# The floor under the sums of squares of q and k: VectorE before, GpSimd after

## The chip, the cores and the metric

The kernel runs on the eight cores of one Trainium2 chip. Each core takes half of one batch item and needs nothing from the others while it runs. The metric is the device time of the slowest core in microseconds (us); lower is better. Engine names in the profile are PE (TensorE matmul), PEld (TensorE weight load), DVE (VectorE), ACT (ScalarE), POOL (GpSimd) and SP (SyncE, which here issues the DMAs).

## The reference

The input is `x` of shape (4, 1024, 128). A linear attention block with normalizations comes first. Then come six layers of windowed attention with 16 heads of 64, each followed by a gated feed-forward block. What the change touches is the L2 normalization of q and k in the windowed attention:

```python
def l2norm(t):
    return t / jnp.maximum(jnp.linalg.norm(t, axis=-1, keepdims=True), 1e-12)

def attn_layer(x, Wqkv, qs, ksc, Wo):
    qkv = x @ Wqkv
    q, k, v = jnp.split(qkv, 3, -1)      # then into 16 heads of 64
    q = l2norm(q) * qs
    k = l2norm(k) * ksc
    ...                                  # rotary turn of q and k
    out = local_attention(q, k, v)       # windows of 32, softmax over 64 keys
    return out @ Wo
```

## The kernel before

A core holds five tiles of 128 tokens. The six layers are cut into units: one unit is one tile and one quad of heads (four heads), so 5 x 4 = 20 units make a layer and 120 the whole. The program is a software pipeline written out by hand. The loop over slots `n` stands once for each engine, and in slot `n` each engine does the steps of several units, each with its own lag; semaphores with absolute counts tie the engines together. Nothing but this written order decides what follows what on an engine.

The path of a unit `u` is this. PE projects q and k into one PSUM bank (L993, waits until VectorE has read the bank for the unit before). ScalarE squares the bank (L871). In slot `u` VectorE sums the squares of each head (L604, `sumsq[:, r, 0]`, 8 values in a row: four heads of q and four of k), puts the floor 1e-24 under the sums (L676, `sumsq[:, r, 1]`), and multiplies the bank with the rotary tables (L690, then L694 twice, into `rot_memory`). The end of L694 lets PE start the next projection. In slot `u + 1` VectorE adds the two rotary parts of q (L668), and GpSimd adds those of k (L768), raises the floored sums to the power -0.5 (L777, `rnorm`) and scales k with them (L785). PE transposes the result in slot `u + 2` (L1094). For older units, VectorE masks the scores and finds their maxima (L626), makes the bias of the exponential (L646, reads `rnorm`), and inverts the row sums (L609); GpSimd multiplies the probabilities with them (L755), and PE transposes these one slot later (L1081).

Beside this, VectorE rounds the next layer's weights (L423, L429), makes rotary tables (L438) and copies X into `xw` (L515, L518, once in four units); GpSimd makes the low part of the weights (L730, 12 in a layer) and the reciprocal roots of the feed-forward's variance (L772). Each layer's three feed-forward chunks are spread over five slots each. Slots 6, 10 and 18 of a layer (counted from 0) hold their gelu; in slots 7, 11 and 19 their residual is added, and there GpSimd divides the probabilities after the power instead of before it (`squares_first`). Layers are counted from 0 too, and the rows below name a slot by its number in the layer.

On VectorE the floor stands behind L668, in slot `u`; its wait is for VectorE's own L604. GpSimd waits for it (`floor_done`) a slot later.

Of the kernel before, what the change touches and what calls it, by code (L numbers as in the profile page):

```python
# [9 lines left out]
ALU = mybir.AluOpType  # L10
# [73 lines left out]
def kernel_program(nc, x, wkv_t, bkv, wq_t, bq, gn_w, gn_b, wo_t, bo,  # L84
                   Wqkv, q_scale, k_scale, Wo, ln_g, ln_b, W1, b1, W2, b2,
                   rotary, band, ident_dram, block_in, seam_in, out):
    with ExitStack() as ctx:
        def sb(name, shape, dtype=F32):
            return ctx.enter_context(nc.sbuf_tensor(name, shape, dtype))
# [4 lines left out]
        def sems(names):  # L94
            return [sem(name) for name in names.split()]
# [67 lines left out]
        sumsq = sb("sumsq", [P, ROT_RING, 2, 2 * QH])  # L163
# [47 lines left out]
        rot_done, qsum_done, ssq_done, floor_done, max_done, nbias_done, rsum_done, y_written = sems(  # L211
            "rot_done qsum_done ssq_done floor_done max_done nbias_done rsum_done y_written")
# [28 lines left out]
        def pieces(n, slots):  # L241
            return [divmod(i, 3) for i, slot in enumerate(slots) if slot == n % UL]
# [6 lines left out]
        def unit(n, lag):  # L249

            return n - lag if 0 <= n - lag < UNITS else None

        def parts(u):

            return u // UL, u % UL // QUADS, u % QUADS
# [5 lines left out]
        def chunk(n, lag):  # L261

            return CHUNK_AT.get(n - lag)
# [5 lines left out]
        def result(n, stage):  # L269

            return next((c for c, slot in enumerate(RESULT_SLOTS[stage]) if slot == n), None)
# [5 lines left out]
        def squares_first(n):  # L277

            return chunk(n, 4) is not None

        def chunk_columns(f):
            tiles = CHUNKS[f % NCH]
            return tiles[0] * P, len(tiles)
# [104 lines left out]
        def _(dve):  # L388
# [136 lines left out]
            def stats(f):  # L525
                _, tiles = chunk_columns(f)
                dve.wait_ge(ft_done, f + 1)
                for i in range(tiles):
                    last = dve.bn_stats(fstat[:, i, :], f_ps(f)[0][:, i * P:(i + 1) * P])
                last.then_inc(fstat_done, 1)  # L530
                dve.wait_ge(fstat_done, f + 1)
                for i in range(tiles):
                    last = dve.bn_aggr(fmv[:, i, :], fstat[:, i, :])
                last.then_inc(faggr_done, 1)
                dve.wait_ge(faggr_done, f + 1)
                dve.tensor_scalar(fvar[:, 0:tiles], fmv[:, 0:tiles, 1], EPS, None, ALU.add).then_inc(eps_done, 1)

            def normalize(f):
                _, tiles = chunk_columns(f)
                dve.wait_ge(frs_done, f + 1)  # L540
                for i in range(tiles):
                    last = dve.tensor_scalar(fnorm[:, i, :], f_ps(f)[0][:, i * P:(i + 1) * P],
                                             fmv[:, i, 0:1], frs[:, i:i + 1], ALU.subtract, ALU.mult)
                last.then_inc(fnorm_done, 1)
# [65 lines left out]

            for n in range(SLOTS):
                l_now, _, j_now = parts(n)

                if n < len(steps := (out_stats, out_residual, layers_input)):
# [5 lines left out]
                if (u := unit(n, MAX_LAG)) is not None:  # L620

                    l, t, j = parts(u)
                    r = u % SCORE_RING
# [47 lines left out]
                if (u := unit(n, 0)) is not None:  # L671
                    l, t, j = parts(u)
                    r = u % ROT_RING

                    dve.wait_ge(ssq_done, u + 1)
                    dve.tensor_scalar(sumsq[:, r, 1, :], sumsq[:, r, 0, :], 1e-24, None, ALU.max).then_inc(floor_done, 1)  # L676
                if (f := chunk(n, 2)) is not None:

                    w = chunk_columns(f)[1] * P
# [38 lines left out]
        @blk.gpsimd  # L718
        def _(pool):
            def ln_pow(call, halves):  # L720
                for h, half in enumerate(halves):
                    here = slice(half[0], half[-1] + 1)
                    pool.wait_ge(ln_var_done, LN_CALLS[call] + h + 1)
                    pool.tensor_tensor(ln_rs[:, here], ln_var[:, here], half_neg[:, 0:len(half)],
                                       ALU.pow).then_inc(ln_rs_done, 1)

            def split_weights(l, j, s):

                pool.wait_ge(w_high, l * PIECES + j * 3 + s + 1)
                pool.tensor_tensor(wqkv_lo[:, l % 2, j, s], wqkv[:, j, s], wqkv_hi[:, l % 2, j, s],  # L730
                                   ALU.subtract).then_inc(w_split, 1)


            pool.memset(half_neg[:], -0.5).then_inc(memory_set, 1)
            pool.memset(X[:, 0:WIN + 1], 0.0).then_inc(memory_set, 1)
            pool.memset(k_sb[:, :, :, 0:WIN], 0.0).then_inc(memory_set, 1)
            pool.wait_ge(memory_set, NSET)
            ln_pow("x", WHOLE)
            for j in range(2):
                for s in range(3):  # L740
                    split_weights(0, j, s)
            pool.wait_ge(a_var, 1)
            pool.tensor_tensor(gstat[:, 2:3], gstat[:, 1:2], half_neg[:, 0:1], ALU.pow).then_inc(a_rs, 1)
            for s in range(3):
                split_weights(0, 2, s)
            ln_pow(("out", 0), LOCAL[0:1])
            ln_pow(("x1", 0), LOCAL[0:1])
            for s in range(3):
                split_weights(0, 3, s)

            def divide_probs(n):
                if (u := unit(n, PROBS_LAG)) is not None:
                    r = u % PROB_RING
                    pool.wait_ge(rsum_done, u + 1)
                    pool.tensor_tensor(probs[:, r], probs[:, r], rsum[:, r, :, None].broadcast_to([P, QH, GK]),  # L755
                                       ALU.mult).then_inc(probs_done, 1)

            for n in range(SLOTS):
                if n < len(calls := ("out", "x1")):
                    ln_pow((calls[n], 1), LOCAL[1:2])  # L760
                if not squares_first(n):
                    divide_probs(n)
                if (u := unit(n, K_LAG)) is not None:

                    r = u % ROT_RING
                    k_cos, k_sin = (rot[:, r, part, QH:2 * QH, :] for part in range(2))
                    pool.wait_ge(rot_done, u + 1)
                    pool.tensor_tensor(k_cos, k_cos, k_sin, ALU.add).then_inc(ksum_done, 1)  # L768
                if (f := chunk(n, 1)) is not None:
                    tiles = chunk_columns(f)[1]  # L770
                    pool.wait_ge(eps_done, f + 1)
                    pool.tensor_tensor(frs[:, 0:tiles], fvar[:, 0:tiles], half_neg[:, 0:tiles],  # L772
                                       ALU.pow).then_inc(frs_done, 1)
                if (u := unit(n, K_LAG)) is not None:

                    pool.wait_ge(floor_done, u + 1)
                    pool.tensor_tensor(rnorm[:, u % NORM_RING, :], sumsq[:, r, 1, :], half_neg[:, 0:2 * QH],  # L777
                                       ALU.pow).then_inc(rnorm_done, 1)
                if squares_first(n):

                    divide_probs(n)
                if (u := unit(n, K_LAG)) is not None:
                    pool.wait_ge(rnorm_done, u + 1)
                    pool.wait_ge(ksum_done, u + 1)
                    pool.tensor_tensor(k_cos, k_cos, rnorm[:, u % NORM_RING, QH:2 * QH, None].broadcast_to([P, QH, DH]),  # L785
                                       ALU.mult).then_inc(kscale_done, 1)
                if n < UNITS - UL:
                    for j, s in pieces(n, SPLIT_SLOTS):
                        split_weights(n // UL + 1, j, s)
                if (u := unit(n, YW_LAG)) is not None and u % UL == QUADS - 1:  # L790
                    pool.wait_ge(y_written, u // QUADS + 1)

                    column = Y[:, SEAM:SEAM + 1]
                    pool.tensor_tensor(column, column, seam[:], ALU.mult).then_inc(y_seam, 1)

                if (c := result(n, "stats")) is not None:
                    ln_pow(("final", c), [CHUNKS[c]])
# [437 lines left out]
```

## Time and profile before

| | us |
|---|---|
| median of 3 runs | 709.12 |
| lowest and highest run | 705.62, 713.1 |
| span of the profiled execution, slowest core (1) | 704.0 |
| spans of the eight cores | 696.9 to 704.0 |
| busy on that core: DVE, PE, ACT, POOL | 618.8, 587.1, 551.3, 532.4 |

The profiled execution is one run; what is known of its own time is its span from the first to the last instruction on the slowest core, 704.0 us. The median of the timed runs is 5.1 us above that span, which covers what lies around it and the spread of the runs. Busy is the union of an engine's instructions. An instruction is shown with its start, its duration, and where the engine was idle ahead of it, with the idle time and what ended it in brackets.

### The profile page before, as it was taken

To read this page: it belongs to the slowest core of one execution; us is meant where nothing else is said; L and a number is where in the kernel's file an instruction comes from. 1 tells how busy PE (TensorE), PEld (TensorE's weight loads), DVE (VectorE), ACT (ScalarE), POOL (GpSimd) and SP (SyncE) were. 2 spreads that over 40 slices of the span, in tenths; PEclk is the share of its full clock that TensorE was granted. 3 is DMA by queue.
4 is the path that set the end of the run, shared out by engine and by line. 5 is a ranking of instruction groups with operands and counts; after the bars stand their busy time and mean duration, and the time that the engine had idled before them with its cause. 6 is when DMAs were issued, how large, how long until landed. Compare 5 with 4: busy or idle time off the path is not lost. (4 is left out here: it accounts for less than half of the span.)

```text
span 704.0 us, 19522 instructions; the slowest of 8 cores (696.9 to 704.0 us)
## 1 busy us (share of the span) xinstructions
PE 587.1 (83%) x6588; PEld 476.6 (68%) x6588; DVE 618.8 (88%) x2538; ACT 551.3 (78%) x1761; POOL 532.4 (76%) x593
## 2 busy tenths in 40 slices
PE   6447888899888899888899888899898899889884
PEld 6235666777766777766777766777776778777763
DVE  4688899999999999999999899999999989899845
ACT  1226778889878888878988888888888889889881
POOL 1557899788879788879888789788879788779621
PEclk9757899999999999999999999999999999999996
DMA  6501121241211241211241211241211211111100
GB/s 179 160 27 44 51 64 45 67 125 46 55 45 38 67 136 47 60 38 42 65 136 47 49 49 41 67 135 47 57 47 41 69 38 46 32 39 47 35 25 19
DMA packets 65623, 43.42 MB, mean 62 GB/s; under 512 B 22262, under 2 KB 64628, under 8 KB 65524
## 3 DMA queue, kind: packets, MB, share of 16 engines
q1 hardware_dynamic: 65524, 42.18, 22.8%
q8 instruction: 53, 0.87, 0.5%
q14 instruction: 46, 0.38, 0.2%
HBM read 18.23 MB, written 0.33 MB: 26 GB/s over the span
## 5 line engine op out<-in xcount | busy, mean ns | idle before, releaser
L993 PE MATMUL bank<-wqkv_hi,xw 128*128 128x512 f32 x480 | 185.6, 398 | 82.0 <-DVE rot_memory L694 75.5
L922 ACT ACTIVATE probs<-scores,nbias,rnorm 128x96 f32<-128x96 f32 x480 | 218.3, 464 | 6.1 <-DVE nbias L646 5.6
L777 POOL TENSOR_TENSOR rnorm<-sumsq,half_neg 128x8 f32<-128x8 f32 x120 | 201.5, 1679 | 0.0
L993 PEld LDWEIGHTS bank<-wqkv_hi,xw 128*128 128x128 f32 x480 | 93.1, 194 | 120.6 <-issue 59.2
L755 POOL TENSOR_TENSOR probs<-probs,rsum 128x384 f32<-128x384 f32 x120 | 101.7, 847 | 94.9 <-DVE rsum L609 94.2
L871 ACT ACTIVATE square<-bank 128x512 f32<-128x512 f32 x120 | 71.7, 598 | 92.7 <-PE bank L993 91.9
L768 POOL TENSOR_TENSOR rot_memory<-rot_memory 128x256 f32<-128x256 f32 x120 | 91.1, 759 | 9.0 <-DVE rot_memory L694 8.9
L604 DVE TENSOR_REDUCE sumsq<-square 128x8 f32<-128x512 f32 x120 | 82.0, 683 | 16.3 <-ACT square L871 14.2
L922 ACT ACTIVATION_READ_ACCUMULATOR probs<-scores,nbias,rnorm 128x1 f32 x480 | 94.6, 197 | 0.0
L626 DVE CUSTOM_DVE_ANT_0 scores<-bank,masks 128x96 f32<-128x96 f32 x480 | 91.4, 245 | 1.8 <-PE bank L1108 1.8
L694 DVE TENSOR_TENSOR rot_memory<-bank,tables 128x256 f32<-128x256 f32 x240 | 89.2, 413 | 0.0
L993 PE MATMUL bank<-wqkv_lo,xw 128*128 128x512 f32 x240 | 84.0, 350 | 0.0
L690 DVE TENSOR_TENSOR rot_memory<-bank,tables 128x512 f32<-128x512 f32 x120 | 82.0, 684 | 0.9
L785 POOL TENSOR_TENSOR rot_memory<-rot_memory,rnorm 128x256 f32<-128x256 f32 x120 | 76.6, 638 | 8.2
L1143 PE MATMUL bank<-pT,vs_memory 96*64 96x64 f32 x1920 | 82.5, 228 | 0.0
L1094 PE MATMUL bank<-ident,rot_memory 128*128 128x128 f32 x480 | 76.8, 285 | 0.9 <-DVE oT L597 0.6
L1081 PE MATMUL bank<-ident,probs 128*96 128x128 f32 x480 | 75.4, 281 | 2.4 <-issue 1.4
L1143 PEld LDWEIGHTS bank<-pT,vs_memory 96*64 96x64 f32 x1920 | 65.9, 138 | 14.7 <-issue 0.4
L1129 PE MATMUL bank<-oT,wo 128*128 128x128 f32 x480 | 73.6, 276 | 0.9 <-ACT oT L866 0.9
L901 ACT ACTIVATE pT<-bank 96x512 f32<-96x512 f32 x120 | 70.3, 586 | 4.2 <-PE bank L1081 4.2
L1108 PE MATMUL bank<-k_sb,q_sb 64*64 64x96 f32 x1920 | 69.2, 261 | 3.6 <-DVE rowmax L626 3.1
L1081 PEld LDWEIGHTS bank<-ident,probs 128*96 128x96 f32 x480 | 56.3, 130 | 16.7 <-issue 7.6
(107 smaller groups left out, 1192.4 us busy)
## 6 DMA issues: line engine op xcount, KB each, us to landing
vs_memory<-raw_memory SPq DMA_DIRECT2D x120, 96.0 KB, 2.0
wqkv<-in_Wqkv SPq DMA_DIRECT2D x24, 384.0 KB, 6.7
vs_memory<-raw_memory SPq DMA_DIRECT2D x120, 64.0 KB, 2.0
wo<-in_Wo SPq DMA_DIRECT2D x6, 512.0 KB, 5.3
vs_memory<-raw_memory SPq DMA_DIRECT2D x96, 32.0 KB, 1.9
w<-in_W SPq DMA_DIRECT2D x6, 341.0 KB
w<-in_W SPq DMA_DIRECT2D x6, 128.0 KB
vs_memory<-k_sb SPq DMA_DIRECT2D x24, 32.0 KB, 2.0
```

What stands on the lines that cost most here:

```text
L604: dve.tensor_reduce(sumsq[:, r, 0, :], square[:], AX.X, ALU.add).then_inc(ssq_done, 1)
L626: last = dve.tensor_tensor_reduce(scores[:, r, h, :], S_PS[h % 2][:, (h // 2) * GK:(h // 2 + 1) * GK], masks[:, t, :], 1.0, -3e38, ALU.add ...
L690: dve.tensor_tensor(cos_sin[:, 0], heads, tab[:, :, 0, None, :].broadcast_to([P, 2, QH, DH]), ALU.mult)
L694: last = dve.tensor_tensor(cos_sin[:, 1, :, :, there], heads[:, :, :, here], tab[:, :, 1, None, here].broadcast_to([P, 2, QH, HALF]), ALU. ...
L755: pool.tensor_tensor(probs[:, r], probs[:, r], rsum[:, r, :, None].broadcast_to([P, QH, GK]), ALU.mult).then_inc(probs_done, 1)
L768: pool.tensor_tensor(k_cos, k_cos, k_sin, ALU.add).then_inc(ksum_done, 1)
L777: pool.tensor_tensor(rnorm[:, u % NORM_RING, :], sumsq[:, r, 1, :], half_neg[:, 0:2 * QH], ALU.pow).then_inc(rnorm_done, 1)
L922: last = act.activation(probs[:, u % PROB_RING, h, :], scores[:, u % SCORE_RING, h, :], ACT.Exp, bias=nbias[:, u % SCORE_RING, h:h + 1], s ...
L993: last = pe.matmul(dst, xw[:, g % 2, part, :], w[:, l % 2, j, columns].rearrange("p a n -> p (a n)"), start=(i == 0), stop=(i == 2))
L1081: last = pe.transpose(VP_PS[0:GK, h * P:h * P + P], probs[:, u % PROB_RING, h, :], ident[:])
L1094: last = pe.transpose(QO_PS[:, c * P:c * P + P], rot[:, u % ROT_RING, 0, 2 * c:2 * c + 2].rearrange("p h d -> p (h d)"), ident[:])
L1143: last = pe.matmul(QO_PS[64 * side:64 * side + 64, c * P + g * GQ:c * P + (g + 1) * GQ], vs[:, u % V_RING, g, h * DH:(h + 1) * DH], pT[:, ...
```

## The change

The floor leaves VectorE's stream and is issued by GpSimd, directly ahead of its power. It now runs a slot later than before, waits for VectorE's sum (`ssq_done`), and the power behind it waits for GpSimd's own floor (`floor_done`). Operands, values and buffers stay the same. From the removed lines (675 and 676) to the new ones, line numbers of the changed kernel are two lower: L690 becomes L688, L694 L692, L730 L728, L755 L753, L768 L766. The new floor is L775; L777 and L785 keep their numbers.

```diff
@@ VectorE, slot n, unit u = n
                     r = u % ROT_RING
 
-                    dve.wait_ge(ssq_done, u + 1)
-                    dve.tensor_scalar(sumsq[:, r, 1, :], sumsq[:, r, 0, :], 1e-24, None, ALU.max).then_inc(floor_done, 1)
                 if (f := chunk(n, 2)) is not None:
@@ GpSimd, slot n, unit u = n - 1
                 if (u := unit(n, K_LAG)) is not None:
 
+                    pool.wait_ge(ssq_done, u + 1)
+                    pool.tensor_scalar(sumsq[:, r, 1, :], sumsq[:, r, 0, :], 1e-24, None, ALU.max).then_inc(floor_done, 1)
                     pool.wait_ge(floor_done, u + 1)
                     pool.tensor_tensor(rnorm[:, u % NORM_RING, :], sumsq[:, r, 1, :], half_neg[:, 0:2 * QH],
                                        ALU.pow).then_inc(rnorm_done, 1)
```

On VectorE, the end of a slot in the middle of a layer, before:

```order
L604 TENSOR_REDUCE sumsq<-square 128x8
L668 TENSOR_TENSOR rot_memory<-rot_memory 128x256
L676 TENSOR_SCALAR sumsq<-sumsq 128x8
L690 TENSOR_TENSOR rot_memory<-bank,tables 128x512
L694 TENSOR_TENSOR rot_memory<-bank,tables 128x8x32 x2
```

The same place after:

```order
L604 TENSOR_REDUCE sumsq<-square 128x8
L668 TENSOR_TENSOR rot_memory<-rot_memory 128x256
L688 TENSOR_TENSOR rot_memory<-bank,tables 128x512
L692 TENSOR_TENSOR rot_memory<-bank,tables 128x8x32 x2
```

The rotary products now follow the sum of q directly. On GpSimd, two slots in a row before:

```order
L755 TENSOR_TENSOR probs<-probs,rsum 128x384
L768 TENSOR_TENSOR rot_memory<-rot_memory 128x256
L777 TENSOR_TENSOR rnorm<-sumsq,half_neg 128x8
L785 TENSOR_TENSOR rot_memory<-rot_memory,rnorm 128x256
L755 TENSOR_TENSOR probs<-probs,rsum 128x384
L768 TENSOR_TENSOR rot_memory<-rot_memory 128x256
```

The same place after:

```order
L753 TENSOR_TENSOR probs<-probs,rsum 128x384
L766 TENSOR_TENSOR rot_memory<-rot_memory 128x256
L775 TENSOR_SCALAR sumsq<-sumsq 128x8
L777 TENSOR_TENSOR rnorm<-sumsq,half_neg 128x8
L785 TENSOR_TENSOR rot_memory<-rot_memory,rnorm 128x256
L753 TENSOR_TENSOR probs<-probs,rsum 128x384
L766 TENSOR_TENSOR rot_memory<-rot_memory 128x256
```

The floor stands between the sum of k and the power, once in each of the 120 units; the power and the scaling of k move behind it.

## Rows read from the trace of the kernel before

**Rows 1.** The page's head and busy times: us (share of the span) xinstructions.

```profile
span 704.0 us, 19522 instructions; the slowest of 8 cores (696.9 to 704.0 us)
...
PE 587.1 (83%) x6588; PEld 476.6 (68%) x6588; DVE 618.8 (88%) x2538; ACT 551.3 (78%) x1761; POOL 532.4 (76%) x593
```

**Rows 2.** Who waited for whom: us in total, times, longest.

```profile
POOL probs L755 <- DVE rsum L609: 94.2, 92, 2.7
...
PE bank L993 <- DVE rot_memory L694: 75.5, 78, 3.9
...
DVE fxn_lo L681 <- ACT fxn L844: 5.5, 13, 1.6
```

**Rows 3.** Timeline of a plain slot (slot 1 of layer 2): start, us, engine, line.

```profile
251.13 0.83 POOL L755 TENSOR_TENSOR probs<-probs,rsum 128x384 f32<-128x384 f32 x1 [0.52 <-DVE rsum L609]
...
251.91 0.72 POOL L768 TENSOR_TENSOR rot_memory<-rot_memory 128x256 f32<-128x256 f32 x1
...
252.60 1.64 POOL L777 TENSOR_TENSOR rnorm<-sumsq,half_neg 128x8 f32<-128x8 f32 x1
252.76 0.42 DVE L668 TENSOR_TENSOR rot_memory<-rot_memory 128x256 f32<-128x256 f32 x1
...
253.09 0.17 DVE L676 TENSOR_SCALAR sumsq<-sumsq 128x8 f32<-128x8 f32 x1
...
253.16 0.69 DVE L690 TENSOR_TENSOR rot_memory<-bank,tables 128x512 f32<-128x512 f32 x1
...
254.31 0.61 POOL L785 TENSOR_TENSOR rot_memory<-rot_memory,rnorm 128x256 f32<-128x256 f32 x1
...
254.66 0.47 PE L993 MATMUL bank<-wqkv_hi,xw 128*128 128x512 f32 x1 [0.20 <-DVE rot_memory L694]
...
255.23 0.83 POOL L755 TENSOR_TENSOR probs<-probs,rsum 128x384 f32<-128x384 f32 x1 [0.30 <-DVE rsum L609]
...
255.86 0.60 PE L1094 MATMUL bank<-ident,rot_memory 128*128 128x128 f32 x4
```

**Rows 4.** VectorE's groups by line, the floor: busy us, mean ns, idle before.

```profile
L676 DVE TENSOR_SCALAR sumsq<-sumsq 128x8 f32<-128x8 f32 x120 | 31.6, 263 | 0.0
```

**Rows 5.** The floor by its line: duration ns min/median/max, first and last start.

```profile
L676 DVE TENSOR_SCALAR sumsq<-sumsq x120: 156/164/798, 40.2 to 661.8; 128x8 f32<-128x8 f32 x120
```

**Rows 6.** Timeline of slot 11 of the same layer.

```profile
306.81 0.99 POOL L755 TENSOR_TENSOR probs<-probs,rsum 128x384 f32<-128x384 f32 x1 [1.11 <-DVE rsum L609]
...
307.03 0.79 DVE L676 TENSOR_SCALAR sumsq<-sumsq 128x8 f32<-128x8 f32 x1
```

**Rows 7.** Timeline of slot 10.

```profile
300.15 0.74 POOL L785 TENSOR_TENSOR rot_memory<-rot_memory,rnorm 128x256 f32<-128x256 f32 x1
...
300.34 0.70 DVE L518 TENSOR_TENSOR xw<-X,xw 128x128 fp32r<-128x128 f32 x1
...
300.86 1.45 POOL L730 TENSOR_TENSOR wqkv_lo<-wqkv,wqkv_hi 128x256 fp32r<-128x256 f32 x2
...
300.96 0.69 DVE L676 TENSOR_SCALAR sumsq<-sumsq 128x8 f32<-128x8 f32 x1
```

**Rows 8.** GpSimd's groups by line: busy us, mean ns, idle before.

```profile
L772 POOL TENSOR_TENSOR frs<-fvar,half_neg 128x2 f32<-128x2 f32 (+1 forms) x18 | 11.7, 652 | 8.8 <-DVE fvar L536 7.6
...
L794 POOL TENSOR_TENSOR Y<-Y,seam 128x1 f32<-128x1 f32 x6 | 1.1, 184 | 0.0
...
L734 POOL MEMSET half_neg<- 128x8 f32 x1 | 0.1, 104 | 0.3 <-POOLq L1228 0.3
```

**Rows 9.** Timeline of slot 16.

```profile
330.75 0.73 POOL L768 TENSOR_TENSOR rot_memory<-rot_memory 128x256 f32<-128x256 f32 x1
...
330.93 0.57 DVE L536 TENSOR_SCALAR fvar<-fmv 128x2 f32<-128x2 f32 x1
```

**Rows 10.** Timeline of slot 6.

```profile
276.89 0.61 POOL L785 TENSOR_TENSOR rot_memory<-rot_memory,rnorm 128x256 f32<-128x256 f32 x1
...
276.97 0.82 DVE L668 TENSOR_TENSOR rot_memory<-rot_memory 128x256 f32<-128x256 f32 x1
```

## The prediction, written before the changed kernel ran

> **What bounds the kernel now.** I began with the page's busy times: VectorE is busy for 618.8 of 704.0 us, PE for 587.1, ScalarE for 551.3, GpSimd for 532.4 [rows 1]. An average does not say which of them ends a slot, so the chain of waits came next. The two longest waits that matter here both end on VectorE: GpSimd stood 94.2 us in 92 waits for VectorE's inverted row sums, and PE stood 75.5 us in 78 waits for L694, which frees the projection's bank [rows 2]. Nobody waits long for GpSimd. Last came the timeline of a plain slot, for the places of the floor and of GpSimd's steps [rows 3].
>
> There the slot is a loop. L694 ends, PE projects the next unit, ScalarE squares it, VectorE sums, adds q, puts the floor, and multiplies up to the next L694. While PE and ScalarE have the bank, VectorE does its other work (row sums, scores, bias). So two things can end a slot, the loop or VectorE's own list of work, and the floor L676 lies on both: after the sum that the loop waits for, and ahead of L694. A shorter floor shortens the slot in either case. That, not the 88%, is why its time counts.
>
> **What leaves VectorE.** The 120 floors are busy for 31.6 us, 263 ns each in the mean [rows 4]. That is not yet what their removal frees, since VectorE starts an instruction before the one ahead has ended: L676 starts at 253.09 and takes 0.17, and L690 starts at 253.16 [rows 3]. The floor holds up its successor by 0.07 us, and 0.10 of its duration is overlapped. So removal frees 31.6 - 120 x 0.10 = 19.6 us. In 16 units the instruction behind the floor is L681, which waits for ScalarE anyway [rows 2]; there the 0.07 is not won, 1.1 us. That leaves **18.5 us**.
>
> These 18.5 us are not spread evenly. The median floor takes 164 ns, the longest 798 [rows 5]; 120 x (263 - 164) ns = 11.9 us are stretching, and in the timeline they fall on 24 floors, all around the feed-forward slots. What stretches them is GpSimd: in slot 11 the floor starts at 307.03, 0.22 into L755, and ends at 307.82, just behind L755's end at 307.80 [rows 6]; in slot 10 it waits for the first of two weight splits [rows 7]. It is not every GpSimd instruction: the floor at 253.09 to 253.26 lies wholly inside the power, 252.60 to 254.24, and took 0.17 [rows 3]. L690 and L694, which take the floor's place, read PSUM and a table; the group means and the rows around these slots show no such stretching of them, so I take it that this wait is not handed to them. The other 6.6 us are 0.07 in each of the 96 remaining units; PE has 0.20 us of waiting for L694 in a plain slot [rows 3], so it can follow a loop that is 0.07 shorter.
>
> The Trainium skill (SBUF — State Buffer, section "Who interferes with whom") says that VectorE and GpSimd share a pair of SBUF ports under an exclusive lock, which VectorE's tensor_scalar can take and for which instructions with two SBUF inputs contend, and that the second one to come waits until the first has finished. The stretched floor of slot 11 agrees, with 0.79 us; the unstretched one inside the power, 0.17 us, does not, so the measurement decides that the power does not hold the ports for its whole duration. By the page's rule every floor inside a power would be a long one, and about 1 us more could be won in each such slot; by the rows only the 24 are.
>
> **What comes to GpSimd.** No max on GpSimd stands in the trace. From below, a memset of the same 128x8 takes 0.104 us; from above, a reciprocal root over one or two columns takes 0.652; the nearest in kind is a multiplication of 128x1 with 0.184 [rows 8]. I take 0.20. The power now waits for an instruction of its own engine, as L785 does behind the power: 254.31 against an end at 254.24, 0.07 us, where L768 without such a wait starts 0.05 ahead of L755's end [rows 3]. The wait and the lost overlap come to about 0.1, of which 0.04 belongs to the new instruction's own overlap with L768. So GpSimd's list grows by about 0.28 us in each unit, 34 us in all (0.18 to 0.75 by the bounds, 22 to 90 us).
>
> Is that hidden? In a plain slot GpSimd works from 251.13 to its next L755 at 255.23 with 0.30 idle, so its list is 3.80 us of 4.10 [rows 3]. It becomes 4.08, against a slot of 4.10 - 0.07 = 4.03. GpSimd is then as late as the loop, within 0.05 us, where it had 0.30 to spare. Behind it, the scaled k ends at 254.92 and PE takes it at 255.86 [rows 3], 0.94 us of cover; in the tightest slots (1, 2, 13, 14) I read 0.3 to 0.5 in the timeline, which 0.28 just eats. The divided probabilities are needed a slot later and have over 2 us. So the addition is hidden at my price, but barely, and the cover is gone after it.
>
> What it does cost is where VectorE meets GpSimd's later instructions. In slot 16 GpSimd is late already, and VectorE's L536 waits there for L768 to end (it starts at 330.93 and ends at 331.50, L768 ends at 331.48) [rows 9]; with about 0.35 more lateness from slots 14 and 15 that is 5 x 0.35 = 1.8 us. In a plain slot L768 ends at 252.63 and L668 starts at 252.76 [rows 3]; the new max lies between, and where L668 comes within its 0.2 us I count 0.1 for some ten units, 1 us. Together **3 us lost**.
>
> And something is given back. L785 comes 0.28 later. In slot 6 it started at 276.89, 0.08 ahead of L668, which took 0.82 for 0.42 [rows 10]; in slot 10 it started 0.19 ahead of L518, which took 0.70 and ended behind it [rows 7]. Later by 0.28 it lets both go first; slot 19 has the same pattern. Of at most 12 such units x 0.42 = 5 us I count **3 us won**, since L785 can as well land on a weight rounding at the slot's end.
>
> The sum: -18.5 + 3 - 3 = -18.5 us. The rows come from an execution whose span is 704.0; I carry the difference over to the median of the runs, 709.1 - 18.5 = **690.6 us**. Its own range: with the whole 5 us given back and no loss, 709.1 - 18.5 - 5 = 685.6; with the loss doubled, nothing given back and the 6.6 us of the plain units lost to the now tight GpSimd, 709.1 - 18.5 + 6 + 6.6 = 703.2.
>
> The Trainium skill (GPSIMD Engine Reference, section 4.1, "Engine selection") speaks against the move: it sends an elementwise max to VectorE and calls GpSimd about twice as slow with two inputs, roughly at line rate with one. No row here shows a one-input operation beside the memset. By that rate an estimate for the max is VectorE's own 0.16 us, and the sum would stay where it is.
>
> **Rivals.** (1) *GpSimd becomes the bound*, slower than before. The place is the plain slots 1 to 5 and 13 to 17, ten in a layer, sixty in all; the mechanism is that L785 comes so late that PE waits for the scaled k, and the loop then turns at GpSimd's pace. If the max costs what the short reciprocal root does, 0.65, the list grows by 0.73 to 4.53 us, 0.50 over the slot: 60 x 0.50 = 30 us lost against 18.5 won, **721**. The point from which it decides: 60 x (a - 0.23) = 18.5 at an addition of a = 0.54, so a max of some 0.46 us. For it speaks that the power over the same eight values takes 1.64 [rows 3]; against it, that a power's price is in its arithmetic and a one-column multiplication takes 0.184.
>
> (2) *The stretching is handed on*: L668, L515, L518 or the weight roundings run into the GpSimd instructions that the floor had waited out. Then of 18.5 us only the 6.6 of the plain units stay, less the 3 lost: **705**. For it speaks slot 10, where L518 is stretched just ahead of a stretched floor; against it, that the floor is the last of that kind ahead of L690.
>
> (3) *PE or ScalarE is next*: in feed-forward slots ScalarE's gelu and exponentials end soon after VectorE, and about half of the 18.5 us is not passed on: **700**. For it speaks ScalarE's 78% and the wait of L681 for it; against it PE's 75.5 us of waiting for L694.
>
> (4) *All that is given back, and more*: an earlier L694 takes VectorE's casts out of GpSimd's way too: **682**.
>
> That the change does not do what it says is excluded by the order of instructions above.
>
> **Chances.** Forecast 0.45, (1) 0.12, (2) 0.15, (3) 0.18, (4) 0.10. A difference of 1% (7 us) is about what a measurement of this kernel can tell from none. Faster by over 1% means under 702.0: nearly all of the forecast, four fifths of (3), (4), and a little of (2), 0.71. Within 1%: most of (2) and the rest of (3), 0.17. Slower: (1), 0.12. A range from 683 to 707 leaves out (1) and half of (4).
>
> **What would show it.** In the changed kernel's page VectorE's busy time should fall by about 30 us with no L676 left, and GpSimd's rise by about 25 with L775 at 0.2 us. GpSimd's wait for L609 should fall from 94 us to under 70. L668's mean should not rise above its present 0.46. PE should still wait for L692 and not for L785. The forecast is wrong in its main term if VectorE's idle time grows by as much as its work shrinks, and it is wrong in price if L775 takes over 0.45 us or PE's L1094 shows waits for GpSimd.

## The result, and the profile after

The changed kernel takes **687.2 us** (median of 4 runs, 683.6 to 689.3) beside 709.7 us for the kernel before, a ratio of 0.968 with a 95% interval of 0.963 to 0.974. By the ratio that is 22.4 us less, where the forecast was 18.5 less. In a later session the ratio was 0.970 (0.967 to 0.973). Some executions run in a slower state in which some cores are granted a lower clock; medians and ratios here are those of the fast runs alone.

The page's head and busy times of the kernel after [rows 1]:

```profile
span 683.8 us, 19522 instructions; the slowest of 8 cores (676.6 to 683.8 us)
...
PE 584.1 (85%) x6588; PEld 470.8 (69%) x6588; DVE 598.1 (87%) x2418; ACT 550.8 (81%) x1761; POOL 572.6 (84%) x713
```

The span is shorter by 20.2 us and VectorE's busy time by 20.7, so its idle time stayed where it was (704.0 - 618.8 = 85.2 before, 85.7 after). What left VectorE's busy time left the span. The floors' 31.6 us did not come off in full because busy time is a union and the floors overlapped their neighbours: the union of before's other VectorE instructions is shorter by 15.8 us only. The durations of all other VectorE lines add up to 752.4 us before and 752.3 after, so in sum nothing else grew or shrank, though single lines did (below). GpSimd's busy time rose by 40.2. The waits [rows 2]:

```profile
PE bank L993 <- DVE rot_memory L692: 50.9, 63, 3.8
...
POOL probs L753 <- DVE rsum L609: 34.1, 33, 2.7
...
PEld bank L1094 <- POOL rot_memory L785: 10.6, 12, 1.3
...
PE bank L1094 <- POOL rot_memory L785: 6.5, 9, 1.0
```

GpSimd's slack shrank from 94.2 to 34.1 us, PE's wait for the rotary products from 75.5 to 50.9, and a new wait is there: PE for GpSimd's scaled k (PE's matmuls showed none before). Of its 6.5 us, 5.1 sit in slot 17. The groups of after:

```profile
L777 POOL TENSOR_TENSOR rnorm<-sumsq,half_neg 128x8 f32<-128x8 f32 x120 | 203.9, 1699 | 10.0
...
L668 DVE TENSOR_TENSOR rot_memory<-rot_memory 128x256 f32<-128x256 f32 x120 | 52.6, 439 | 0.0
...
L646 DVE SCALAR_TENSOR_TENSOR nbias<-rowmax,rnorm 128x4 f32<-128x4 f32 x120 | 37.8, 315 | 3.0
...
L775 POOL TENSOR_SCALAR sumsq<-sumsq 128x8 f32<-128x8 f32 x120 | 36.9, 308 | 0.0
```

And the bias in the kernel before:

```profile
L646 DVE SCALAR_TENSOR_TENSOR nbias<-rowmax,rnorm 128x4 f32<-128x4 f32 x120 | 26.9, 224 | 3.0
```

The bias L646 is what grew most, by 10.9 us; L423, L515, L668, L518 and a few others shrank by about as much together. A plain slot (slot 1 of layer 2) shows why L646 grew. In before it began 0.64 us into the L755 of [rows 3] and ended with it (251.97, L755 at 251.96):

```profile
251.77 0.20 DVE L646 SCALAR_TENSOR_TENSOR nbias<-rowmax,rnorm 128x4 f32<-128x4 f32 x1
```

The same slot after begins at 243.04:

```profile
243.96 0.83 POOL L753 TENSOR_TENSOR probs<-probs,rsum 128x384 f32<-128x384 f32 x1
...
244.47 0.33 DVE L646 SCALAR_TENSOR_TENSOR nbias<-rowmax,rnorm 128x4 f32<-128x4 f32 x1
244.74 0.73 POOL L766 TENSOR_TENSOR rot_memory<-rot_memory 128x256 f32<-128x256 f32 x1
...
245.38 0.41 DVE L668 TENSOR_TENSOR rot_memory<-rot_memory 128x256 f32<-128x256 f32 x1
...
245.44 0.46 POOL L775 TENSOR_SCALAR sumsq<-sumsq 128x8 f32<-128x8 f32 x1
...
245.98 1.67 POOL L777 TENSOR_TENSOR rnorm<-sumsq,half_neg 128x8 f32<-128x8 f32 x1
```

L753 has no idle time ahead of it any more: here GpSimd's list is what sets it. L646 starts 0.51 us into L753 and again ends (244.80) just behind it (244.79), so the later L753 has made it longer. In return GpSimd's floor L775 waits for VectorE's L668 (it ends at 245.90, L668 at 245.79), and takes 0.46 where it takes 0.24 alone. The power starts 0.08 behind its floor's end.

Slots 6 and 10 of the same layer show the gain. Slot 6 [rows 10], then slot 10 [rows 7]:

```profile
269.75 0.41 DVE L668 TENSOR_TENSOR rot_memory<-rot_memory 128x256 f32<-128x256 f32 x1
270.06 0.61 POOL L785 TENSOR_TENSOR rot_memory<-rot_memory,rnorm 128x256 f32<-128x256 f32 x1
270.08 0.68 DVE L688 TENSOR_TENSOR rot_memory<-bank,tables 128x512 f32<-128x512 f32 x1
...
293.73 0.28 DVE L518 TENSOR_TENSOR xw<-X,xw 128x128 fp32r<-128x128 f32 x1
293.93 0.68 DVE L688 TENSOR_TENSOR rot_memory<-bank,tables 128x512 f32<-128x512 f32 x1
294.18 0.61 POOL L785 TENSOR_TENSOR rot_memory<-rot_memory,rnorm 128x256 f32<-128x256 f32 x1
```

L785 now starts after L668 (0.41, was 0.82) and after L518 (0.28, was 0.70) have started, and no floor of 0.69 follows. From the timelines I took each slot's length, from the end of one unit's second rotary product to that of the next, as a mean over layers 1 to 4. Slot 6 fell from 6.85 to 5.83 us, slot 10 from 6.75 to 5.96, slot 15 from 5.78 to 5.04, slot 18 from 6.33 to 5.91 and slot 19 from 7.30 to 6.28; slot 2 grew from 4.30 to 4.61 and slot 17 from 4.76 to 5.16. Slots 4, 8 and 9 differ between the layers of one kernel, in several kernels by 1 us and more, so nothing is read from them on one core.

Most of that goes with TensorE's granted clock, which falls to half (1.2 GHz) for short stretches. Over the eight cores of a profile, layers 1 to 4 are 32 passes. In the kernel before, slots 0 and 1 together take 8.20 to 8.22 us in the 11 passes at full clock, and 9.39 to 9.56 in the 21 where such a stretch falls in them; slots 8 and 9 take 8.50 to 8.52 in 27 passes, and 10.24 to 11.47 in the five with a stretch. In the kernel after, slots 0 and 1 have a stretch in none of the 32, slots 8 and 9 in 22 (9.82 to 9.92, against 8.43 to 8.45). In all, these 32 passes have 43 such stretches before and 26 after; at the 1.3 us that one costs in slots 0 and 1 that is an estimated 0.7 us in a layer, or 4 us of the change's gain, that goes with the clock. The prediction had no such term.

### The profile page after: what moved, and what is told of

It is laid out like the page before. It is cut to its first block and busy times, and to the rows that moved or that the text cites. A ratio compares the mean times of both kernels' runs of the same rounds, so it can differ in the third digit from the quotient of the medians.

```text
span 683.8 us, 19522 instructions; the slowest of 8 cores (676.6 to 683.8 us)
## 1 busy us (share of the span) xinstructions
PE 584.1 (85%) x6588; PEld 470.8 (69%) x6588; DVE 598.1 (87%) x2418; ACT 550.8 (81%) x1761; POOL 572.6 (84%) x713
## 5 line engine op out<-in xcount | busy, mean ns | idle before, releaser
L993 PE MATMUL bank<-wqkv_hi,xw 128*128 128x512 f32 x480 | 183.4, 393 | 58.3 <-DVE rot_memory L692 50.9
L777 POOL TENSOR_TENSOR rnorm<-sumsq,half_neg 128x8 f32<-128x8 f32 x120 | 203.9, 1699 | 10.0
L753 POOL TENSOR_TENSOR probs<-probs,rsum 128x384 f32<-128x384 f32 x120 | 102.0, 850 | 34.4 <-DVE rsum L609 34.1
L766 POOL TENSOR_TENSOR rot_memory<-rot_memory 128x256 f32<-128x256 f32 x120 | 92.5, 771 | 2.7 <-DVE rot_memory L692 2.7
L692 DVE TENSOR_TENSOR rot_memory<-bank,tables 128x256 f32<-128x256 f32 x240 | 89.1, 412 | 0.0
L785 POOL TENSOR_TENSOR rot_memory<-rot_memory,rnorm 128x256 f32<-128x256 f32 x120 | 76.1, 634 | 8.1
L688 DVE TENSOR_TENSOR rot_memory<-bank,tables 128x512 f32<-128x512 f32 x120 | 82.0, 683 | 0.9
L1081 PEld LDWEIGHTS bank<-ident,probs 128*96 128x96 f32 x480 | 54.1, 128 | 21.2 <-issue 11.3
```

Source lines behind the costliest of these rows:

```text
L688: dve.tensor_tensor(cos_sin[:, 0], heads, tab[:, :, 0, None, :].broadcast_to([P, 2, QH, DH]), ALU.mult)
L692: last = dve.tensor_tensor(cos_sin[:, 1, :, :, there], heads[:, :, :, here], tab[:, :, 1, None, here].broadcast_to([P, 2, QH, HALF]), ALU. ...
L993: last = pe.matmul(dst, xw[:, g % 2, part, :], w[:, l % 2, j, columns].rearrange("p a n -> p (a n)"), start=(i == 0), stop=(i == 2))
L1081: last = pe.transpose(VP_PS[0:GK, h * P:h * P + P], probs[:, u % PROB_RING, h, :], ident[:])
```

## The experiments

Each run gives its median, the median of before on the same chip where it is new, and the ratio with its 95% interval. Gains in us are worked out from the ratio. An instruction is *stretched* where it takes clearly longer than the shortest ones of its line and shape.

**The two halves of the change, each alone.** First the floor removed, with nothing put on GpSimd:

```diff
-   dve.wait_ge(ssq_done, u + 1)
-   dve.tensor_scalar(sumsq[:, r, 1, :], sumsq[:, r, 0, :], 1e-24, None, ALU.max).then_inc(floor_done, 1)
-   pool.wait_ge(floor_done, u + 1)
-   pool.tensor_tensor(rnorm[...], sumsq[:, r, 1, :], half_neg[...], ALU.pow)
+   pool.wait_ge(ssq_done, u + 1)
+   pool.tensor_tensor(rnorm[...], sumsq[:, r, 0, :], half_neg[...], ALU.pow)
```

> Leaves the floor out on both engines: GpSimd raises the bare sums to the power. VectorE's stream is that of the changed kernel, GpSimd's list is that of the kernel before. Theory A (VectorE's time between the sum and L694 is what counts; GpSimd's longer list only costs): the gain of the changed kernel without its costs, 680 to 687 us, and L646's mean back from 315 to about 225 ns. Rival B (the gain comes from GpSimd's later L785, which lets L668 and L518 go first): without the delay most of the gain is gone, 700 to 706 us.

689.7 against 707.7, 0.977 (0.972 to 0.982): 16 us won (12.5 to 19.7). That misses theory A's 680 to 687 and lies far from rival B's 700 to 706: the removal gives most of the gain, not all of it. The durations of all VectorE lines but the floor add up to 751.8 us, against 752.4 before, so in sum the floor's stretching was not handed on. Within that sum it moved: L518 went from 13.9 to 17.4. The kernel after is faster than this one, although it has 120 instructions more: the ratios' intervals just overlap, but the mean span of the eight cores, over these runs on one chip, is 703.4 us before, 684.1 here and 680.5 after. By that measure the removal gives 19.3 us.

Then the addition alone: VectorE keeps its floor, and GpSimd applies a second one.

```diff
    pool.wait_ge(floor_done, u + 1)
+   pool.tensor_scalar(sumsq[:, r, 2, :], sumsq[:, r, 1, :], 1e-24, None, ALU.max).then_inc(again_done, 1)
+   pool.wait_ge(again_done, u + 1)
-   pool.tensor_tensor(rnorm[...], sumsq[:, r, 1, :], half_neg[...], ALU.pow)
+   pool.tensor_tensor(rnorm[...], sumsq[:, r, 2, :], half_neg[...], ALU.pow)
```

> The floor on both engines: VectorE's stays where it was, and GpSimd puts a second one on its result ahead of the power, so that GpSimd's list is as long as in the changed kernel while VectorE keeps its own. Theory A: slower than before by what GpSimd's lateness costs, 712 to 722 us. Rival B: the later L785 alone helps, 695 to 705 us.

698.2, 0.987 (0.984 to 0.990): pure extra work on GpSimd made the kernel 9 us faster, as rival B said. A longer GpSimd list is no cost here but a gain; where the gain arises was still to be found.

**The stretching of the floor.** VectorE keeps a floor in a form with one tile as input, a maximum over the pair (sum, 1e-24):

```diff
-   dve.tensor_scalar(sumsq[:, r, 1, :], sumsq[:, r, 0, :], 1e-24, None, ALU.max).then_inc(floor_done, 1)
+   dve.tensor_reduce(floored[:, r], sumsq[:, r].rearrange("p c h -> p h c"), AX.X, ALU.max).then_inc(floor_done, 1)
```

> The floor stays on VectorE at its place, but as a tensor_reduce with max over the pair (sum, 1e-24), a form of which the trace shows no stretching (L604: 671 to 689 ns). Theory A: the 11.9 us of stretching are gone and the 0.07 us in each unit stay: 697 to 701 us, and no floor above 200 ns. Rival C (the stretching is handed on to the next instruction that shares ports with GpSimd): 706 to 710 us.

699.3, 0.988 (0.983 to 0.992): 8.8 us (5.4 to 12.2). This floor by its line:

```profile
L679 DVE TENSOR_REDUCE floored<-sumsq x120: 154/160/170, 41.3 to 655.1; 128x8 f32<-128x16 f32 x120
```

It is never stretched, where the old form reached 798 ns [rows 5]. The Trainium skill (SBUF — State Buffer, section "Who interferes with whom") says that VectorE's tensor_reduce never contends with GpSimd on this chip, while tensor_scalar can; these 120 durations agree. So about half of the removal's gain, 8.8 of 16, is the stretching (11.9 us in the rows); by the mean span of the cores it is 12.4 of 19.3.

**How much lateness GpSimd bears.** The kernel after with a second floor on GpSimd, and the kernel after with its floor first in the slot, ahead of L753, instead of ahead of the power:

```diff
    pool.tensor_scalar(sumsq[:, r, 1, :], sumsq[:, r, 0, :], 1e-24, None, ALU.max).then_inc(floor_done, 1)
    pool.wait_ge(floor_done, u + 1)
+   pool.tensor_scalar(sumsq[:, r, 2, :], sumsq[:, r, 1, :], 1e-24, None, ALU.max).then_inc(again_done, 1)
+   pool.wait_ge(again_done, u + 1)
```

> The changed kernel with a second max on GpSimd behind the first, so that GpSimd's list is longer by about 0.33 us more in each unit. By the prediction's rival (GpSimd becomes the bound at an addition of 0.54 us to the list), the list of about 4.5 us is then 0.4 us over a plain slot: sixty such slots, 700 to 712 us. If GpSimd's lateness goes on being cover: 684 to 692 us.

703.2 against 710.1, 0.990 (0.987 to 0.993), some 15 us slower than the kernel after (0.990 - 0.968 = 0.022 of 707). Its waits:

```profile
PEld bank L1096 <- POOL rot_memory L787: 44.6, 61, 2.6
...
PE bank L1096 <- POOL rot_memory L787: 27.4, 37, 2.3
```

This is the first rival's mechanism: PE waits for the scaled k (27.4 us, against 6.5 in after). With one floor the wait is there in one slot of a layer; with two it is in many.

```diff
+   if (u := unit(n, K_LAG)) is not None:      # first in the slot
+       pool.wait_ge(ssq_done, u + 1)
+       pool.tensor_scalar(sumsq[:, r, 1, :], sumsq[:, r, 0, :], 1e-24, None, ALU.max).then_inc(floor_done, 1)
    ...
-   pool.wait_ge(ssq_done, u + 1)
-   pool.tensor_scalar(sumsq[:, r, 1, :], sumsq[:, r, 0, :], 1e-24, None, ALU.max).then_inc(floor_done, 1)
```

> The floor on GpSimd as in the changed kernel, but first in the slot, ahead of L753, where GpSimd may still wait for VectorE's row sums; the power then no longer waits for the instruction just ahead of it. Theory A (GpSimd's lateness costs part of the gain): 0.1 us less in GpSimd's list in each unit, 682 to 686 us, with L646's mean under 300 ns. If GpSimd's lateness costs nothing: 687 us as the changed kernel.

684.7, 0.968 (0.965 to 0.972), within theory A's range; after itself had 0.970 (0.967 to 0.973) on the same chip, so no difference is shown. L646's mean fell to 258 ns, as theory A had it, and the time did not follow clearly.

**Where the delay pays.** The second floor of the kernel "addition alone", in some slots only:

```diff
+   again = (chunk(n, 3) is not None or chunk(n, 4) is not None)      # slots 6, 7, 10, 11, 18, 19
+   again = not (chunk(n, 3) is not None or chunk(n, 4) is not None)  # the other fourteen
```

> The kernel before, with its floor on VectorE, and a second floor on GpSimd ahead of the power in the slots with gelu and residual alone (6, 7, 10, 11, 18, 19 of each layer). With the second floor in all slots the kernel became 9.5 us faster. Theory D (what gains is the order of GpSimd's and VectorE's port users in these slots, L785 against the floor, L668 and L518, and L755 against L515): all of the 9.5 us or more, 693 to 700 us. Rival E (the gain comes from the plain slots, or from a phase that any delay shifts): 704 to 710 us.

701.4 against 710.1, 0.985 (0.978 to 0.992).

> The kernel before with the second floor on GpSimd in the other 14 slots of each layer alone. Theory D: these slots only pay, by GpSimd's lateness and L646's longer waits: 709 to 716 us. Rival E: 698 to 703 us.

700.7, 0.987 (0.983 to 0.990). My expectation failed here: either half gives as much as the whole (0.987), so the gains do not add up. Something is switched, not summed. It shows in slot 19, where all of these kernels are 1.06 us shorter than before, and behind it in slots 0 and 1, where the half-clock stretches of 21 passes before are down to none or one in each of the three. That slot before (layer 2, beginning at 344.92):

```profile
348.88 0.83 POOL L755 TENSOR_TENSOR probs<-probs,rsum 128x384 f32<-128x384 f32 x1 [0.20 <-DVE rsum L609]
348.94 0.85 DVE L515 CAST xw<-X 128x128 fp32r<-128x128 f32 x1
...
349.67 0.61 POOL L785 TENSOR_TENSOR rot_memory<-rot_memory,rnorm 128x256 f32<-128x256 f32 x1
349.71 0.85 DVE L668 TENSOR_TENSOR rot_memory<-rot_memory 128x256 f32<-128x256 f32 x1
350.48 0.28 DVE L518 TENSOR_TENSOR xw<-X,xw 128x128 fp32r<-128x128 f32 x1
```

GpSimd's L755 starts 0.06 us ahead of L515, which takes 0.85; L785 starts 0.04 ahead of L668, which takes 0.85. The same slot after, beginning at 334.33:

```profile
338.47 0.23 DVE L515 CAST xw<-X 128x128 fp32r<-128x128 f32 x1
338.61 0.42 DVE L668 TENSOR_TENSOR rot_memory<-rot_memory 128x256 f32<-128x256 f32 x1
338.95 0.28 DVE L518 TENSOR_TENSOR xw<-X,xw 128x128 fp32r<-128x128 f32 x1
...
339.88 0.82 POOL L753 TENSOR_TENSOR probs<-probs,rsum 128x384 f32<-128x384 f32 x1
```

VectorE's three go first, in 0.23, 0.42 and 0.28. To test this I put the second floor in slot 19 alone:

```diff
+   again = n % UL == UL - 1
```

> The kernel before (VectorE floors), with a second floor on GpSimd ahead of its power in slot 19 of each layer alone, one unit in twenty. Theory (a delay of GpSimd pays because it lets VectorE's L515 and L668 go first in slot 19): slot 19 falls from 7.30 to about 6.24 us and the other slots stay as before within 0.1, so the layers 0 to 4 gain 5 x 1.06 = 5.3 us, ratio about 0.9925 (0.989 to 0.996), L515 there takes 0.23 and no 0.85, L668 0.42 and no 0.85. Rival (the late L755 only comes from lateness gathered in the slots ahead, since in slot 19 the divide stands behind the power and L515 is already running into it): slot 19 stays above 7.0 and the ratio is within 0.998 to 1.003. A third way: slot 19 falls, but slots 0 to 2 give it back; ratio 0.998 with slot 19 at 6.3.

706.9 against 707.6, 1.000 (0.998 to 1.002): no gain. The theory as I had put it failed, and the slot says why (layer 1, beginning at 238.70):

```profile
242.71 0.23 DVE L515 CAST xw<-X 128x128 fp32r<-128x128 f32 x1
242.79 0.83 POOL L755 TENSOR_TENSOR probs<-probs,rsum 128x384 f32<-128x384 f32 x1
242.85 1.05 DVE L668 TENSOR_TENSOR rot_memory<-rot_memory 128x256 f32<-128x256 f32 x1
243.83 0.70 DVE L518 TENSOR_TENSOR xw<-X,xw 128x128 fp32r<-128x128 f32 x1
```

In the kernel before, L755 had waited 0.20 us, so 0.32 of extra work moved it by 0.13 only. It let L515 go and met L668 instead; slot 19 stayed at 7.29 here. So I put three extra floors there, to move it past all of them:

```diff
+   for c in (1, 2, 2):
+       pool.tensor_scalar(sumsq[:, r, 2, :], sumsq[:, r, c, :], 1e-24, None, ALU.max).then_inc(again_done, 1)
+       agains += 1
+       pool.wait_ge(again_done, agains)
```

> The kernel before, with three extra floors in a row on GpSimd ahead of its power, in slot 19 of each layer alone (one extra floor there moved L755 only from 3.96 to 4.09 after the slot's start, since it had waited 0.20 for L609; it then missed L515 and hit L668). Theory (slot 19 is long when GpSimd's divide starts while VectorE's L515, L668 and L518 run, 4.01 to 4.77 after the slot's start, and short when it starts behind them, however late): two more extra floors of 0.24 + 0.08 each bring L755 to about 4.75, so L515 takes 0.23, L668 0.42, L518 0.28, and slot 19 falls from 7.30 to 6.24, 1.06 x 5 = 5.3 us, of which slots 0 and 1 take back what the kernel with one extra floor lost there (about 0.7 of its gain): ratio 0.9935 to 0.998, although GpSimd has 15 instructions more. Rival (GpSimd's lateness in slot 19 is itself what slots 0 and 1 pay for, PE waiting for the scaled k): slot 19 at 6.24, slots 0 and 1 longer by 1.0 together or more, ratio 0.999 or higher. Third (the short slot 19 of the other kernels has another cause): slot 19 stays above 6.7.

698.6 against 706.9, 0.989 (0.986 to 0.991): 8.1 us won by 18 superfluous instructions, more than I had expected. Its slot 19 (layer 2, beginning at 339.65):

```profile
343.66 0.23 DVE L515 CAST xw<-X 128x128 fp32r<-128x128 f32 x1
343.81 0.42 DVE L668 TENSOR_TENSOR rot_memory<-rot_memory 128x256 f32<-128x256 f32 x1
344.14 0.29 DVE L518 TENSOR_TENSOR xw<-X,xw 128x128 fp32r<-128x128 f32 x1
344.34 0.17 DVE L676 TENSOR_SCALAR sumsq<-sumsq 128x8 f32<-128x8 f32 x1
344.37 0.83 POOL L755 TENSOR_TENSOR probs<-probs,rsum 128x384 f32<-128x384 f32 x1
```

Slot 19 in the order of when the divide starts, counted from the slot's start (layer 1 of each kernel and, for one extra floor, layer 2 too, where GpSimd came later; the kernel with the floor removed and after have no L676):

| kernel | divide starts | VectorE line that is long | slot 19, us |
|---|---|---|---|
| before | 3.96 | L515 0.85, L668 0.85 | 7.30 |
| one extra floor in slot 19 | 4.09 | L668 1.05, L518 0.70 | 7.29 |
| floor removed, nothing added | 4.32 | L518 0.92 | 6.79 |
| one extra floor in slot 19, layer 2 | 4.61 | L676 0.80 | 6.87 |
| three extra floors in slot 19 | 4.71 | none | 6.24 |
| extra floor in the 14 other slots | 4.72 | none | 6.24 |
| extra floor in the six slots | 4.84 | none | 6.24 |
| extra floor everywhere | 5.43 | none | 6.24 |
| after | 5.56 | none | 6.27 |

VectorE's run of short SBUF instructions starts its members from 4.01 to 4.69 (4.13 to 4.61 in after). A divide that starts just ahead of the run or within it makes one or two of them long; once all have started nothing is lost, and more lateness brings no more. That is the switch, worth 1.06 x 5 = 5.3 us. The Trainium skill (SBUF — State Buffer, section "Who interferes with whom") has this as a rule: issue order decides who blocks. The rows agree, and 0.03 us decide: L755 starts 0.03 behind L676 in the last fence, and L676 keeps its 0.17.

Over the eight cores, layers 1 to 4 are shorter by 1.44 us each than before, of which slot 19 has 1.06. The rest largely goes with the clock. At the end of slot 19 PE waits 2.15 us for L694 before, and 1.10 here. Slots 0 and 1 behind it have a half-clock stretch in 21 of 32 passes before, in 19 with one extra floor in slot 19, and in none here (8.19 to 8.21 us in all 32). At 1.3 us each that is some 0.9 us in a layer. Slots 8 and 9 take most of it back, with a stretch in 23 passes where before had five; slots 12 and 13 have one in none, where before had six. Why a stretch moves from one slot to another is not shown. Slot by slot the 9 us of the extra floor everywhere are not worked out here.

**Two attempts at a better kernel.** One took the row maxima out of SBUF, so that L646 would have no SBUF input from them:

```diff
-   rowmax = sb("rowmax", [P, SCORE_RING, QH])
+   rowmax = S_PS[0][:, 400:400 + SCORE_RING * QH].rearrange("p (r h) -> p r h", r=SCORE_RING)
-   wait(pe, max_done, u)
+   wait(pe, nbias_done, u)
```

> The changed kernel with the maxima of a row kept in a spare part of a scores bank in PSUM instead of SBUF, so that L646 has one SBUF input; PE waits for L646 instead of the last maximum before it writes the next scores. In the changed kernel L646 is stretched by 22 us in sum, 11 more than before. Theory A (this stretching is the main price of GpSimd's lateness and lies on VectorE's path): 670 to 682 us, L646's mean under 160 ns. Rival F (it is cover, or PE's longer wait takes it back): 685 to 692 us.

690.1 against 710.1, 0.974 (0.968 to 0.980): no gain over after, as rival F said. L646 fell to 161 ns in the mean and is not stretched at all, but writing the maxima into PSUM made the reads of the accumulator longer, 138 ns in the mean for 480 of them where the kernel after has 80, and L668 takes 526 ns in the mean. So what L646's stretch costs is not settled by it.

The other moved four of the twenty floors back to VectorE, in the reduction form, for slots that had grown, or seemed to:

```diff
+   def vector_floors(u):
+       return (u + 1) % UL in (2, 4, 7, 17)
```

> The kernel after, but the floors of the units whose power stands in slots 2, 4, 7 and 17 of a layer are on VectorE in the form of a reduction over the pair (sum, 1e-24), which no GpSimd instruction stretches; the other 16 in a layer stay on GpSimd. The values are the same. Theory (lateness of GpSimd pays in some slots and costs in these four: 0.31 + 0.41 + 0.21 + 0.40 = 1.33 us in a layer against before): some 1.0 of it is won back, less 4 x 0.07 on VectorE, 0.7 x 6 = 4 us: 683 (680 to 685 where the kernel after stands at 687). Rival (a slot's loss is paid by where the lateness of the slots ahead puts the collisions, and moving four floors only moves the collisions elsewhere): 686 to 692, with the four slots shorter and others longer.

> The kernel after itself, unchanged, beside the two others on the same chip: 0.968 (0.963 to 0.974) of before. It is there to compare the mixed kernel with.

On one chip, with 707.6 for before: mixed 684.3, 0.967 (0.965 to 0.970); after 686.1, 0.970 (0.967 to 0.973). The time lies where the theory put it, but the intervals overlap, so a better kernel is not shown. Slot 2 fell from 4.61 to 4.24 as meant, slot 7 from 7.98 to 7.80 and slot 17 from 5.17 to 5.09, but slot 3 rose from 5.10 to 5.34 (layers 1 and 2): some of the collisions stayed or went elsewhere, as the rival there said.

## Why the prediction was right, and where it was not

**The floor's removal**, 18.5 us predicted: 16 measured (12.5 to 19.7), 19.3 by the mean span of the cores. That the floor's 11.9 us of stretching were a cost, and that in sum it would not be handed on, was borne out (752.4 and 751.8 us in all other lines, and 8.8 us from a floor that is not stretched, with 11.9 inside its interval).

**GpSimd's price**, 0.20 for the floor and 0.28 for the list: 0.24 alone, and from the floor's start to the power's start 0.32 (e11: three more of them, and the divide 0.75 later). Where VectorE is in its way it takes up to 0.53, and the mean is 0.31. That is between the bounds, and dearer than taken. GpSimd's busy time rose by 40 and not by 25. The Trainium skill (GPSIMD Engine Reference, section 4.1, "Engine selection") calls one input roughly line-rate; the estimate from that, 0.16, was too low.

**"Hidden, but barely"** held in all plain slots but one, layer 0 apart. PE waits for the scaled k, which the prediction had named as a sign of a wrong price: 6.5 us, of which 1.02 in slot 17 of each of layers 0 to 4 and the rest in layer 0. Slot 17 is on rival (1)'s list of plain slots, but not among the four that the prediction called tightest. The wait in layer 2:

```profile
325.96 0.66 PE L1094 MATMUL bank<-ident,rot_memory 128*128 128x128 f32 x4 [1.02 <-POOL rot_memory L785]
```

Slot 17 grew by 0.40 us. A second floor brought the wait to most plain slots, at a cost of 15 us.

**The step that failed is the balance of "3 us lost" and "3 us won"**, which I set to nothing. The mechanism was right in its place: L785 later, L668 and L518 first, in slots 6, 10 and 19. Its size was not. Between the kernel with the floor removed and the kernel after, as medians over the eight cores and layers 1 to 4, slot 6 falls from 6.25 to 5.83, slot 10 from 6.37 to 5.96 and slot 19 from 6.79 to 6.29: 1.33 us in a layer, 6.6 us in five layers, where I counted 3 and had 5 as the bound. Slot 15 gives another 0.66, since VectorE's weight roundings there are 0.28 each instead of 0.70 and 0.82, and slot 16 gives 0.23, together 4.5 us in five. For slot 19 I had read L785 alone; there L755 does the more, since in that slot the divide stands behind the power and moves with it. Against this stand slots 2, 7, 11, 13, 14, 17 and 18, longer by 0.35, 0.17, 0.30, 0.17, 0.20, 0.41 and 0.08, 1.68 us in a layer or 8.4 in five, where I counted 3. Slots 8 and 9 are shorter by 0.55 in the mean, 2.7 in five, since they have a half-clock stretch in 22 of 32 passes instead of in all 32.

So both terms were more than twice what I took, a term of the clock was missing, and the balance lies on the won side: 5.4 us by these slots, 3.6 by the mean span of the cores (684.1 and 680.5), 6 by the ratios (22.4 - 16), with an interval on the 16 that is wider than the difference. That the sum still came within 4 us is in part luck: large terms nearly cancelled where small ones were counted. The removal (16) and the delay alone (9) add up to 25, and the change gives 22: part of slot 19, and of the clock in slots 0 and 1, is won by either. Rival (4)'s way, VectorE's casts out of GpSimd's way by the earlier L694 alone, is not what did it: with only the floor removed the weight roundings L423 take 440 ns in the mean (437 before), and 387 only with the delay.

**The losses** were not where I put them. L536 in slot 16 got shorter (0.37, was 0.57 [rows 9]), and L668's mean fell to 439 ns. What grew is L646, by 10.9 us, which I had not on the list: in the plain slot it already began inside L755 and ended with it, so it takes over the divide's lateness. That is not why VectorE's busy time fell by 20.7 instead of the 30 that I named as a sign: the kernel with the floor removed shows 598.2 us too, with L646 at 229 ns in the mean. The 30 was a slip, for by my own working only 19.6 of the 31.6 us were not overlapped. How much of L646's 10.9 us is on the path is open: the run that took them away put others in their place, and the run with the floor first in the slot took away 7 of them without a clear gain. The waits went as said: GpSimd's for L609 is under 70 (34.1), and PE's main wait is still for L692.

## What to carry to other kernels

Ask of an added instruction not only whether it is hidden but what it delays: on an engine with slack, a few tenths of a microsecond can move a long SBUF instruction out of, or into, a run of short ones on VectorE, and each hit costs the rest of the long one. Such gains are switches, not sums: read from the timeline how far the delay has to reach (0.13 us was useless here, 0.75 was worth 8 us) before adding or moving anything. A small VectorE instruction that must run beside GpSimd is safer in a form that does not contend, as the reduction here (154 to 170 ns in all 120).

## What the runs showed of the hardware

- GpSimd's 128x8 maximum takes 0.24 us undisturbed, beside 0.16 for VectorE's and 0.10 for its own memset of that size; an instruction that waits for the one just ahead on GpSimd starts 0.08 behind its end.
- The blocking goes both ways: GpSimd's floor took 0.46 us while VectorE's L668 ran, and VectorE's L646 took 0.65 in slot 15 while GpSimd's divide ran (its median is 0.21).
- Extra work on an engine that is not the bound made the program faster: 18 instructions by 8 us, 120 by 9 us.
- In the kernel before, slots 0 and 1 together took 8.20 to 8.22 us in every pass at full TensorE clock and 9.39 to 9.56 in every pass with a stretch at half clock; three instructions on GpSimd in the slot ahead, which cut PE's wait for L694 at its end from 2.15 to 1.10 us, took the stretches away from all 32 passes.
